# First turns of a decoder layer reordered: bounds of the first weights split between two engines, first rotation ahead, half of the output weights' low parts a turn later

## The chip, the core and the metric

The kernel runs on one core of a Trainium2 chip. The core has TensorE (matrix products), VectorE, ScalarE, GpSimd and SyncE, each with its own instruction queue, and 16 DMA engines. The metric is the device time of one execution in microseconds; the profiler records one execution with the start, duration and releaser of every instruction.

## The reference

One layer over 32 blocks of 128 rows and 1024 columns: self-attention, cross-attention to a context, and a quantised feed-forward part, each added to its input. The change concerns only how self-attention starts, so only this part is quoted:

```python
x = x + attn(layernorm(x), Wq, Wk, Wv, Wo)
def attn(x, Wq, Wk, Wv, Wo):           # here on blocks of t = 128 rows
    q, k, v = x @ Wq.T, x @ Wk.T, x @ Wv.T     # 32 query heads, 8 key and value heads of 32 columns
    q = q * cos + rotate_half(q) * sin
    k = k * cos + rotate_half(k) * sin
    scores = q @ k.T / sqrt(32), masked to the causal triangle
    return (softmax(scores) @ v) @ Wo.T
```

## The kernel before, in words

All large products are made from fp16 pairs: a float32 matrix is scaled by a power of two, its fp16 rounding is the high part, and what is left is the low part; three products (high by high, high by low, low by high) replace one float32 product. The power of two comes from a bound on the largest absolute value of the whole matrix. For the weights this is done once, at the start. The first weights (`in_qkv`, eight chunks of 128 rows by 1536 columns, one DMA each) are bounded per chunk into `chunk_max[:, 0, k]`, reduced to `wmax`, transposed by TensorE to spread the maximum over the partitions, and turned into the factor `wup` by `power(0)`. Then a ladder follows: ScalarE writes the high part of chunk k (`wqkv_hi`), VectorE the low part (`wqkv_lo`, line 888), TensorE nine products with it. The output weights (`in_o`, eight chunks of 1024 columns) go the same way: bounds on ScalarE (`output_bound`, line 567: the sum of absolute values of each row, gathered by the accumulator of the activation; the written copy goes to the unused `probt`), `output_max`, `output_spread`, `output_power`, then `output_high(k)` on ScalarE and `output_low(k)` on VectorE (line 905). High part k waits for low part k - 2.

Work on the blocks is pipelined in turns. In turn i, block i + 1 is normalised and transposed, block i is projected (`project_q`, `project_kv`) and its queries and keys are rotated (`rope_q`, `rope_k` on VectorE, `rope_sum` on GpSimd, `transpose_rope` on TensorE), block i - 1 goes through scores, mask, exponentials and sums (`masked_max`, `exps`, `invert_sums`, `normalise`, `transpose_prob`, `prob_out`), block i - 2 through `attend`, `at_out`, `at_low` and the output projection, and block i - 3 through the next normalisation. The context of block i is scaled and split beside this (`ctx_*`). The order on each engine is written out by hand in one function `run(i, ln, front, soft, back, post)` per engine; waits are on semaphores. Turns 0, 1 and 2 are unrolled ahead of a loop, so that tests such as `i == 1` put the one-time work on the output weights into them. In turn 0 only `begin` has projected; in turn 2 TensorE makes the first output projection, and before it waits for all low parts of the output weights and for both `at_low` of block 0:

```python
def output_projection(e, h, soft):
    if h == 0:
        if soft:
            pe.wait_ge(s_masked, 8 * (e + 1) + NJ + 2)
        if isinstance(e, int) and e == 0:
            pe.wait_ge(s_wolo, KC)
        pe.wait_ge(s_alo, 2 * e + 2)
```

SyncE issues all DMAs, in this order at the start: block 0, small weights, the eight first weight chunks, context 0, mask, cosine and sine, the eight output weight chunks, two vectors, block 1. Context 1 is loaded when `ctx_low(0)` is done.

## Time and profile before

| What | Value |
|---|---|
| Median of 3 runs | 2621.44 us (2616.79 to 2622.31) |
| Profiled execution | 2621.96 us, span 2620.2 us |
| TensorE busy | 2480.1 us, 95% of the span |
| VectorE busy | 2164.8 us, 83% |
| ScalarE busy | 1822.9 us, 70% |
| GpSimd busy | 1226.0 us, 47% |
| Mean granted TensorE clock | 0.979 of full |

The span is what the profiler saw from the first to the last instruction of the execution; the time has about 1.8 us more around it. Shares are means over the whole span, while the change touches only its first 145 us, so the page's totals say little about it: the rows further down are from that stretch.

### The profile page before, as it was taken

The page shows a single profiled execution, that of the slowest core. Times are in us where ns is not written, and L with a number is a line of the kernel's source. Part 1 is how long each engine was busy: PE and PEld are TensorE (multiplying, and loading weights), DVE is VectorE, ACT ScalarE, POOL GpSimd, SP SyncE. Part 2 cuts the span into 40 slices and gives each one's busy share as a digit, 9 for nine tenths or more (in the row PEclk, how much of TensorE's full clock was granted, in tenths as well). Part 3 has the DMA queues.
Part 4 walks back from the last instruction along what each step waited for, and adds up shares of the span by engine and source line. Part 5 has one row for each costly group of instructions (what it writes and reads, how often), then busy time and mean ns, then how long its engine had stood idle before and what let it go on. Part 6 is the DMA issues. An engine that isn't in the chain of part 4 may idle for free.

```text
span 2620.2 us, 55344 instructions
## 1 busy us (share of the span) xinstructions
PE 2480.1 (95%) x16918; PEld 1522.0 (58%) x17012; DVE 2164.8 (83%) x4289; ACT 1822.9 (70%) x4903; POOL 1226.0 (47%) x1032
## 2 busy tenths in 40 slices
PE   4899999999999999997899999999999999999994
PEld 2455555555555555553566666666666666666663
DVE  7877777777777777775699999999999999999984
ACT  3765566665566655664687887878878788887873
POOL 0434444444444444442355455554645545455552
PEclk7899999999999999998899999999999999999997
DMA  6122222222222222223311111111111111111110
GB/s 228 49 73 96 88 80 78 90 96 96 78 90 73 96 96 96 72 80 121 133 50 49 48 50 62 48 48 48 48 56 56 48 48 48 48 54 58 48 42 16
DMA packets 54257, 188.89 MB, mean 72 GB/s; under 512 B 6208, under 2 KB 7616, under 8 KB 54208
## 3 DMA queue, kind: packets, MB, share of 16 engines
q1 hardware_dynamic: 54208, 188.28, 20.7%
q8 instruction: 26, 0.43, 0.1%
q14 instruction: 23, 0.19, 0.0%
HBM read 121.11 MB, written 67.14 MB: 72 GB/s over the span
## 4 chain that ended last, share of the span: by engine, by line
PE 77%; DVE 10%; issue 7%; POOL 3%; ACT 2%; DMA 1%; POOLq 0%; DVEq 0%; SPq 0%; ACTq 0%
PE acc L920 12%; PE scores L1022 6%; PE acc L1022 6%; PE scores L920 6%; PE bk L2128 5%; PE scores L995 4%; PE scores L942 3%; PE bt L2071 3%; PE acc L1008 2%; PE bt L2060 2%; PE ba L2089 2%; PE ba L2110 2%; PE bu L2110 2%; DVE xb L1674 2%; PE bk L2031 2%
## 5 line engine op out<-in xcount | busy, mean ns | idle before, releaser
L421 ACT ACTIVATE prob<-prob,negmax 128x128 f32<-128x128 f32 x1024 | 396.2, 389 | 234.1 <-DVE negmax L590 234.1
L366 POOL TENSOR_TENSOR prob<-prob,rsum 128x512 f32<-128x512 f32 x256 | 318.5, 1264 | 512.8 <-DVE rsum L594 512.8
L1379 POOL TENSOR_TENSOR wqkv<-wqkv 128x512 f32<-128x512 f32 x256 | 272.8, 1066 | 344.2 <-DVE wqkv L1704 344.2
L920 PE MATMUL acc<-wqkv,xnt_hi 128*128 128x512 f16 x992 | 296.2, 380 | 0.0
L429 ACT COPY probt<-scores 128x512 f32<-128x512 f32 x256 | 147.4, 590 | 183.6 <-PE scores L995 183.6
L2128 PE MATMUL bk<-gm,qet 128*128 128x128 f32 x2048 | 239.3, 275 | 1.8 <-issue 1.2
L2128 PEld LDWEIGHTS bk<-gm,qet 128*128 128x128 f32 x2048 | 233.8, 192 | 2.3 <-issue 1.4
L1470 ACT COPY wqkv<-bt 128x512 f32<-128x512 f32 x256 | 151.5, 592 | 110.8 <-PE bt L2071 92.5
L1700 DVE TENSOR_REDUCE wqkv<-wqkv 128x8 f32<-128x512 f32 x256 | 170.8, 678 | 50.2 <-ACT wqkv L1483 49.9
L1383 POOL TENSOR_TENSOR wqkv<-wqkv 128x512 f16<-128x512 f32 x128 | 139.7, 1092 | 146.4 <-ACT wqkv L1476 146.4
L1483 ACT ACTIVATE wqkv<-wqkv,x_scale_q 128x512 f32<-128x512 f32 x256 | 188.2, 735 | 23.2 <-DVE wqkv L1693 23.2
L421 ACT ACTIVATION_READ_ACCUMULATOR prob<-prob,negmax 128x1 f32 x1024 | 192.5, 188 | 0.0
L586 DVE SCALAR_TENSOR_TENSOR prob<-scores,scale_s,mask_sb 128x512 f32<-128x512 f32 x256 | 189.6, 741 | 1.9 <-PE scores L942 1.9
L920 PE MATMUL acc<-wqkv,xnt_lo 128*128 128x512 f16 x496 | 188.1, 379 | 0.0
L590 DVE TENSOR_REDUCE negmax<-prob 128x4 f32<-128x512 f32 x256 | 175.6, 686 | 8.7
L920 PEld LDWEIGHTS acc<-wqkv,xnt_hi 128*128 128x128 f16 x992 | 92.0, 98 | 154.0 <-issue 27.3
L1683 DVE TENSOR_REDUCE wqkv<-bq 128x8 f32<-128x512 f32 x256 | 172.8, 675 | 9.1 <-PE bq L2017 9.0
L1693 DVE TENSOR_TENSOR wqkv<-bq,wqkv 128x512 f32<-128x512 f32 x256 | 174.4, 681 | 1.3
L1460 ACT ACTIVATE wqkv<-bk,wqkv 128x1024 f32<-128x1024 f32 x128 | 154.5, 1207 | 26.1 <-DVE wqkv L1718 25.7
L362 POOL TENSOR_TENSOR roped<-rope_a,rope_b 128x512 f32<-128x512 f32 (+1 forms) x96 | 107.7, 1122 | 138.6 <-DVE rope_b L605 136.4
L2071 PE MATMUL bt<-x_id,wqkv 128*128 128x128 f32 x1024 | 161.0, 281 | 9.7 <-ACT wqkv L1470 5.9
L1712 DVE TENSOR_REDUCE wqkv<-bk 128x1 f32<-128x1024 f32 x128 | 156.2, 1220 | 15.1 <-PE bk L2033 12.5
(228 smaller groups left out, 6548.3 us busy)
## 6 DMA issues: line engine op xcount, KB each, us to landing
cx_dram<-cx_out SPq DMA_DIRECT2D x32, 513.0 KB, 6.2
wqkv<-cx_dram SPq DMA_DIRECT2D x32, 513.0 KB, 3.5
xa<-x SPq DMA_DIRECT2D x32, 512.0 KB, 3.9
cx_in<-ctx SPq DMA_DIRECT2D x32, 512.0 KB, 4.5
xres<-x SPq DMA_DIRECT2D x32, 512.0 KB, 4.7
x_dram<-x SPq DMA_DIRECT2D x32, 512.0 KB, 2.9
xn_dram<-xn_all SPq DMA_DIRECT2D x32, 512.0 KB, 2.9
wqkv<-xn_dram SPq DMA_DIRECT2D x32, 512.0 KB, 4.4
```

What stands on the lines that cost most here:

```text
L366: nc.gpsimd.tensor_tensor(prob[:, k], prob[:, k], rsum[:, k].unsqueeze(2).to_broadcast([P, NG, P]), ALU.mult).then_inc(s_norm, 1)
L421: last = nc.scalar.activation(prob[:, k, g, :], prob[:, k, g, :], ACT.Exp, bias=negmax[:, k, g:g + 1], accum_out=psums[:, k, g:g + 1])
L586: nc.vector.scalar_tensor_tensor(prob[:, k], scores[:, j, :].rearrange("p (g t) -> p g t", g=NG), scale_s[:, 0:1], mask_sb[:, :].unsqueeze ...
L590: nc.vector.tensor_reduce(negmax[:, k, :], prob[:, k], AX.X, ALU.max, negate=True).then_inc(s_max, 1)
L920: last = nc.tensor.matmul(bank, a[:, k, :], w[:, k, lo:lo + BANK], start=(k == 0 and a is xnt_hi and w is wqkv_hi), stop=(k == KC - 1 and ...
L1022: last = nc.tensor.matmul(bank, a[:, k, :], w[:, k, h * BANK:(h + 1) * BANK], start=(k == 0 and a is at_hi and w is wo_hi), stop=(k == KC ...
L1379: nc.gpsimd.tensor_tensor(e, e, qinv[:, r, :].unsqueeze(2).to_broadcast([P, XH, XD]), ALU.mult).then_inc(S["q_norm"], 1)
L1483: nc.scalar.activation(qe[:, r, :], qe[:, r, :], ACT.Exp, scale=scale_q[:, 0:1]).then_inc(S["q_exp"], 1)
L1683: nc.vector.tensor_reduce(qmax[:, s % RING, :], bq[s % 2][:, :].rearrange("p (h d) -> p h d", d=XD), AX.X, ALU.max).then_inc(S["q_top"], 1)
L1693: nc.vector.tensor_tensor(qe[:, r, :].rearrange("p (h d) -> p h d", d=XD), bq[s % 2][:, :].rearrange("p (h d) -> p h d", d=XD), qmax[:, r, ...
L2071: last = nc.tensor.transpose(b_kt[:, q * P:(q + 1) * P], kexp[:, q, s * P:(s + 1) * P], id32[:, :])
L2128: last = nc.tensor.matmul(tail[h][:, (s % 4) * P:(s % 4 + 1) * P], qet[:, q, s * P:(s + 1) * P], gm[:, q, :], start=(q == 0), stop=(q == N ...
```

## The change

Five edits, on all engines but SyncE:

- ScalarE bounds chunks 1, 3, 5 and 7 of the first weights by the sum of absolute values (as it does with the output weights), after the transposed rows of block 0; VectorE keeps the maxima of chunks 0, 2, 4 and 6. The semaphore `s_osum` counts these four ahead of the eight of the output weights. The splits of two small weights move by one chunk.
- Turn 0 on VectorE is replaced. Context scales of block 0, statistics of block 1, and `ctx_low(0)` go to the end of `begin`, ahead of the first rotation; `begin_rotated` then rotates first, normalises the rows, and takes `output_max` and `output_power`, the latter moved here from turn 1.
- ScalarE bounds the output weights straight after the ladder (three, then `ctx_high(0)`, then five) and not between the copies of turn 0. GpSimd takes the power for block 1 in `begin`.
- TensorE's `output_spread` stands before the transposes of block 1, not after them.
- High parts and low parts 4 to 7 of the output weights are made in turn 2, not in turn 1. All four low parts stand ahead of `ctx_low(2)`.

```diff
--- before.py
+++ after.py
@@ -118,7 +118,9 @@
     swv = staging[:, 2 * XO:3 * XO].rearrange("p (q c) -> p q c", c=P)
     swo = staging[:, 3 * XO:4 * XO].rearrange("p (q c) -> p q c", c=P)
     chunk_max = sb("chunk_max", [P, 2, KC])
-    spill = probt[:, :, :].rearrange("p k t -> p (k t)").bitcast(FP16).rearrange("p (k t) -> p k t", t=E)
+    spill = probt[:, :, :].rearrange("p k t -> p (k t)").bitcast(FP16)
+    spill_o = spill.rearrange("p (k t) -> p k t", t=E)
+    spill_qkv = spill[:, 0:KC // 2 * NQKV].rearrange("p (k t) -> p k t", t=NQKV)
 
     xa = sb("xa", [P, E])
     xn = sb("xn", [P, E])
@@ -399,7 +401,7 @@
                 normalise(c, 6)
             if post:
                 xn2_low(g)
-            if ln:
+            if ln and not (isinstance(i, int) and i == 0):
                 rstd_pow(i + 1)
             if front:
                 rope_sum(i, 2, E, E + 256)
@@ -408,6 +410,7 @@
 
         def begin():
             rstd_pow(0)
+            rstd_pow(1)
 
         walk(pool, run, begin)
         late["gpsimd"] = run
@@ -489,21 +492,26 @@
                 exps(c, 3)
             if isinstance(i, int) and i == 1:
                 output_high(0)
+            if isinstance(i, int) and i == 2:
+                output_high(4)
             if soft:
                 exps(c, 4)
                 exps(c, 5)
             if isinstance(i, int) and i == 1:
                 output_high(1)
+            if isinstance(i, int) and i == 2:
+                output_high(5)
             if back:
                 at_out(e, 1)
             if soft:
                 exps(c, 6)
                 prob_out(c, 0)
-            if front:
+            if isinstance(i, int) and i == 2:
+                output_high(6)
+            if front and not (isinstance(i, int) and i == 0):
                 ctx_high(i)
-            if isinstance(i, int) and i == 0:
-                output_bound(0)
-                output_bound(1)
+            if isinstance(i, int) and i == 2:
+                output_high(7)
             if soft:
                 exps(c, 7)
                 prob_out(c, 1)
@@ -516,39 +524,23 @@
                 output_high(3)
             if front:
                 q_first_out(i)
-            if isinstance(i, int) and i == 0:
-                output_bound(2)
-                output_bound(3)
             if post:
                 xn2_high(g)
             if soft:
                 v_move(c)
                 prob_out(c, 4)
                 prob_out(c, 5)
-            if isinstance(i, int) and i == 1:
-                output_high(4)
             if front:
                 k_out(i)
                 v_out(i)
-            if isinstance(i, int) and i == 0:
-                output_bound(4)
-                output_bound(5)
-                output_bound(6)
-                output_bound(7)
             if soft:
                 prob_out(c, 6)
-            if isinstance(i, int) and i == 1:
-                output_high(5)
             if ln:
                 xnt_high(i + 1, 0)
             if soft:
                 prob_out(c, 7)
-            if isinstance(i, int) and i == 1:
-                output_high(6)
             if ln:
                 xnt_high(i + 1, 1)
-            if isinstance(i, int) and i == 1:
-                output_high(7)
 
         def begin():
             act.wait_ge(s_xpow, 1)
@@ -556,15 +548,25 @@
             nc.scalar.activation(shared["wk_hi"][:, :], swk, ACT.Identity, scale=small[:, 7:8]).then_inc(s_xwhi, 1)
             xnt_high(0, 0)
             xnt_high(0, 1)
+            for k in range(1, KC, 2):
+                act.wait_ge(s_w[k], 16)
+                nc.scalar.activation(spill_qkv[:, k // 2, :], in_qkv[k], ACT.Abs,
+                                     accum_out=chunk_max[:, 0, k:k + 1]).then_inc(s_osum, 1)
             act.wait_ge(s_pow, 1)
             for k in range(KC):
                 if k > 1:
                     act.wait_ge(s_wlo, k - 1)
                 nc.scalar.activation(wqkv_hi[:, k, :], in_qkv[k], ACT.Identity, scale=wup[:, 0:1]).then_inc(s_whi, 1)
+            for k in range(3):
+                output_bound(k)
+            ctx_high(0)
+            for k in range(3, KC):
+                output_bound(k)
 
         def output_bound(k):
             act.wait_ge(s_wo_in, 16 * KC)
-            nc.scalar.activation(spill[:, k, :], in_o[k], ACT.Abs, accum_out=chunk_max[:, 1, k:k + 1]).then_inc(s_osum, 1)
+            act.wait_ge(s_osum, KC // 2)
+            nc.scalar.activation(spill_o[:, k, :], in_o[k], ACT.Abs, accum_out=chunk_max[:, 1, k:k + 1]).then_inc(s_osum, 1)
 
         def output_high(k):
             if k == 0:
@@ -728,14 +730,15 @@
                                            xres[:, cols], ALU.mult, ALU.add).then_inc(s_x1, 1)
 
         def run(i, ln, front, soft, back, post):
+            if isinstance(i, int) and i == 0:
+                begin_rotated()
+                return
             c, e, g = i - 1, i - 2, i - 3
             if front:
                 ctx_all(i)
             if soft:
                 masked_max(c, 0)
                 masked_max(c, 1)
-            if isinstance(i, int) and i == 1:
-                output_power()
             if soft:
                 masked_max(c, 2)
                 masked_max(c, 3)
@@ -758,6 +761,8 @@
                 masked_max(c, 6)
             if isinstance(i, int) and i == 1:
                 output_low(0)
+            if isinstance(i, int) and i == 2:
+                output_low(4)
             if post:
                 ln2_scale(g)
             if soft:
@@ -767,17 +772,23 @@
                 rope_q(i, 0)
             if isinstance(i, int) and i == 1:
                 output_low(1)
+            if isinstance(i, int) and i == 2:
+                output_low(5)
             if front:
                 ctx_up(i)
                 rope_q(i, 1)
             if back:
                 at_low(e, 0)
+            if isinstance(i, int) and i == 2:
+                output_low(6)
             if soft:
                 invert_sums(c, 4)
                 invert_sums(c, 5)
                 invert_sums(c, 6)
             if isinstance(i, int) and i == 1:
                 output_low(2)
+            if isinstance(i, int) and i == 2:
+                output_low(7)
             if front:
                 ctx_low(i)
             if back:
@@ -796,28 +807,17 @@
             if ln:
                 ln_scale(i + 1)
                 ln_rows(i + 1)
-            if isinstance(i, int) and i == 1:
-                output_low(4)
             if back:
                 residual(e, 0)
             if front:
                 q_second_out(i)
-            if isinstance(i, int) and i == 1:
-                output_low(5)
-            if isinstance(i, int) and i == 0:
-                after()
-                output_max()
             if ln:
                 ctx_max(i + 1)
                 xnt_low(i + 1, 0)
-            if isinstance(i, int) and i == 1:
-                output_low(6)
             if back:
                 residual(e, 1)
             if ln:
                 xnt_low(i + 1, 1)
-            if isinstance(i, int) and i == 1:
-                output_low(7)
 
         done = [0]
 
@@ -855,9 +855,10 @@
             nc.vector.tensor_scalar(shared["scale_q"][:, :], small[:, 4:5], 1.0 / (LN_UP * W_UP), None, ALU.mult)
             nc.vector.tensor_scalar(shared["scale_k"][:, :], small[:, 5:6], 1.0 / W_UP, None, ALU.mult)
             for k in range(KC):
-                dve.wait_ge(s_w[k], 16)
-                nc.vector.tensor_reduce(chunk_max[:, 0, k:k + 1], in_qkv[k], AX.X, ALU.max,
-                                        apply_absolute_value=True).then_inc(s_chunk, 1)
+                if k % 2 == 0:
+                    dve.wait_ge(s_w[k], 16)
+                    nc.vector.tensor_reduce(chunk_max[:, 0, k:k + 1], in_qkv[k], AX.X, ALU.max,
+                                            apply_absolute_value=True).then_inc(s_chunk, 1)
                 if k == 0:
                     dve.wait_ge(s_u, 1)
                     for half in range(2):
@@ -868,14 +869,16 @@
                 if k == 2:
                     xnt_low(0, 0)
                     xnt_low(0, 1)
-                if k == 3:
+                if k == 4:
                     dve.wait_ge(s_xwhi, 2)
                     then_next(nc.vector.scalar_tensor_tensor(shared["wq_lo"][:, :], swq, small[:, 6:7], shared["wq_hi"][:, :],
                                                              ALU.mult, ALU.subtract))
-                if k == 4:
+                if k == 6:
                     then_next(nc.vector.scalar_tensor_tensor(shared["wk_lo"][:, :], swk, small[:, 7:8], shared["wk_hi"][:, :],
                                                              ALU.mult, ALU.subtract))
-            dve.wait_ge(s_chunk, KC)
+            dve.wait_ge(s_chunk, KC // 2)
+            dve.sem_inc(s_passed, 1)
+            dve.wait_ge(s_osum, KC // 2)
             nc.vector.tensor_reduce(wmax[:, 0:1], chunk_max[:, 0, :], AX.X, ALU.max).then_inc(s_wmax, 1)
             dve.wait_ge(s_tab, 48)
             for src, up in ((cos_in, cos_up), (sin_in, sin_up)):
@@ -889,6 +892,27 @@
                                                ALU.mult, ALU.subtract).then_inc(s_wlo, 1)
             nc.vector.tensor_scalar(scale_s[:, 0:1], wpow[:, 0:1], DH ** -0.5 / QK_UP ** 2, wpow[:, 0:1],
                                     ALU.mult, ALU.mult)
+            ctx_all(0)
+            ctx_power(0)
+            ln_statistics(1)
+            ctx_down(0)
+            ln_moments(1)
+            ctx_up(0)
+            ln_scale(1)
+            ctx_low(0)
+
+        def begin_rotated():
+            rope_q(0, 0)
+            rope_q(0, 1)
+            rope_k(0)
+            ln_rows(1)
+            ctx_max(1)
+            output_max()
+            q_second_out(0)
+            output_power()
+            xnt_low(1, 0)
+            xnt_low(1, 1)
+            after()
 
         def output_power():
             dve.wait_ge(s_wspread, 2)
@@ -897,7 +921,7 @@
                                            ALU.mult, ALU.mult)
 
         def output_max():
-            dve.wait_ge(s_osum, KC)
+            dve.wait_ge(s_osum, KC // 2 + KC)
             nc.vector.tensor_reduce(wmax[:, 1:2], chunk_max[:, 1, :], AX.X, ALU.max).then_inc(s_wmax, 1)
 
         def output_low(k):
@@ -1060,6 +1084,8 @@
                 transpose_prob(c, 6)
             if front:
                 transpose_rope(i, 2)
+            if isinstance(i, int) and i == 0:
+                output_spread()
             if ln:
                 transpose_xn(i + 1, 0, front)
             if soft:
@@ -1068,8 +1094,6 @@
                 transpose_xn(i + 1, 1, front)
             if back:
                 output_projection(e, 1, soft)
-            if isinstance(i, int) and i == 0:
-                output_spread()
             if ln:
                 spread_max(i + 1)
```

## Rows read from the trace of the kernel before

**Rows 1.** Stretches: length; busy PE, PEld, DVE, ACT, POOL; clock, DMA share, GB/s.
```profile
40.00:41.00 1.00, 1.00 (x6) 0.39 (x5) 1.00 (x2) 0.84 (x2) 0.00 (x0) 0.85 0.00 0
...
105.10:142.70 37.60, 37.60 (x256) 20.38 (x255) 27.07 (x56) 21.66 (x82) 13.26 (x12) 0.95 0.09 29
142.70:178.66 35.96, 35.96 (x256) 19.55 (x255) 27.56 (x60) 22.07 (x82) 16.31 (x14) 1.00 0.26 89
```

**Rows 2.** Chain of waits in order of time, 0 to 145: start, us, what.
```profile
63.89 2.28 ACT probt L567 x5
...
68.07 2.07 PE scores L942 x32
...
99.53 2.06 DVE wo L905
...
105.10 2.02 PE scores L942 x32
...
129.40 5.18 PE scores L1022 x24
```

**Rows 3.** DMA issues of the eight first weight chunks: durations, then time to landing.
```profile
L315 SPq DMA_DIRECT2D wqkv<-wqkv_t x8: 432/486/568, 3.7 to 7.4; - x8
...
DMA to landing us min/median/max: 6.5/11.3/16.0
```

**Rows 4.** The same for the sine table.
```profile
L318 SPq DMA_DIRECT2D sin_in<-sin_signed x1: 2808/2808/2808, 9.5 to 9.5; - x1
...
DMA to landing us min/median/max: 16.0/16.0/16.0
```

**Rows 5.** ScalarE: timeline ahead of the ladder, then the source line of the bounds.
```profile
31.93 3.04 ACT L563 ACTIVATE wqkv<-wqkv,wup 128x1536 f16<-128x1536 f32 x2 [17.29 <-DVE wup L836]
...
L567 ACT ACTIVATE probt<-wo x8: 1041/1048/1057, 55.9 to 65.0; 128x1024 f16<-128x1024 f32 x8
L567 ACT ACTIVATION_READ_ACCUMULATOR probt<-wo x8: 187/191/202, 56.9 to 66.0; 128x1 f32 x8
```

**Rows 6.** VectorE timeline, 12 to 68: start, us, operation, idle ahead of it.
```profile
12.48 1.74 DVE L859 TENSOR_REDUCE chunk_max<-wqkv 128x1 f32<-128x1536 f32 x1
...
25.01 5.07 DVE L859 TENSOR_REDUCE chunk_max<-wqkv 128x1 f32<-128x1536 f32 x3
...
33.54 13.93 DVE L888 SCALAR_TENSOR_TENSOR wqkv<-wqkv,wup 128x1536 f16<-128x1536 f32 x8 [0.39 <-ACT wqkv L563]
...
53.27 0.69 DVE L602 TENSOR_TENSOR rope_a<-acc,cos_up 128x512 f32<-128x512 f32 x1 [5.10 <-PE acc L1097]
...
59.98 1.15 DVE L649 TENSOR_SCALAR xn<-xa,moments,rstd 128x1024 f32<-128x1024 f32 x1
...
66.27 1.21 DVE L659 TENSOR_REDUCE cmax<-cx_in 128x1 f32<-128x1024 f32 x1
```

**Rows 7.** GpSimd timeline, first two sums of the rotation.
```profile
54.70 1.27 POOL L362 TENSOR_TENSOR roped<-rope_a,rope_b 128x512 f32<-128x512 f32 x1 [47.95 <-DVE rope_b L605]
56.14 2.30 POOL L362 TENSOR_TENSOR roped<-rope_a,rope_b 128x512 f32<-128x512 f32 x1 [0.17 <-DVE rope_b L605]
```

**Rows 8.** TensorE timeline, 61 to 105.
```profile
61.19 1.97 PE L985 MATMUL acc<-x_id,xn 128*128 128x128 f32 x8
...
75.48 0.38 PE L920 MATMUL acc<-wqkv,xnt_lo 128*128 128x512 f16 x1
...
99.11 0.69 PE L966 MATMUL acc<-x_id,roped 128*128 128x128 f32 x2 [3.75 <-POOL roped L362]
...
104.65 0.45 PE L973 MATMUL acc<-x_id,cmax 128*128 128x128 f32 x1 [1.23 <-DVE cmax L659]
```

**Rows 9.** VectorE timeline of turn 2: after the wait for scores, and second at_low.
```profile
115.30 0.75 DVE L586 SCALAR_TENSOR_TENSOR prob<-scores,scale_s,mask_sb 128x512 f32<-128x512 f32 x1 [0.17 <-PE scores L942]
...
126.09 0.68 DVE L625 TENSOR_TENSOR at_lo<-acc,at_hi 128x512 f16<-128x512 f32 x1
```

**Rows 10.** Source line of the output weights' low parts: min, median, max of eight.
```profile
L905 DVE SCALAR_TENSOR_TENSOR wo<-wo,wup x8: 1270/1275/2055, 81.7 to 106.8; 128x1024 f16<-128x1024 f32 x8
```

## The prediction

> **What bounds the kernel now.** I read the stretches first. A turn of the steady loop (142.70 to 178.66) is 35.96 us with TensorE busy for all of it at full clock; the last turn before the loop, turn 2 (105.10 to 142.70), is 37.60 us, TensorE again busy throughout, but at a mean clock of 0.95 [rows 1]. So nothing that VectorE, ScalarE or GpSimd gain after 105.10 can shorten the kernel, while anything that they lose can, once their slack is gone. All gain must come from before 105.10. There the chain of waits alternates between engines: chunk maxima on VectorE up to 30.1 [rows 6], ScalarE's bounds of the output weights up to 66.17, the first scores at 68.07, VectorE's low parts of the output weights at 99.53 (2.06 us), the second scores at 105.10 [rows 2]. Every microsecond taken off this chain comes off the span, because the steady loop then merely starts earlier. The change touches three stretches that end there, and puts work into turn 2, where TensorE waits for nobody today.
>
> **A. First weights' bounds (0 to 30 us).** VectorE reduces eight chunks of 1536 columns, 1.69 us each (three in 5.07), and is occupied without a gap from 12.48 to 30.1, where the reduction over the chunks follows [rows 6]. The change gives chunks 1, 3, 5, 7 to ScalarE, which idles 17.29 us ahead of 31.93 [rows 5]. VectorE's list shrinks by 4 x 1.69 = 6.8 us and would end at 23.4. ScalarE's price for one chunk: 1.52 us (two of that size in 3.04) and a read of the accumulator of 0.19, which overlaps a little [rows 5]: 1.7 us. Free from 14.6, it needs chunk 7, issued at 7.4 and landing 16.0 us later, at 23.4 [rows 3]; chunks 1, 3 and 5 are done by then, since the first landed at 3.7 + 6.5 = 10.2 and the eight are 13.2 / 7 = 1.9 us apart [rows 3]. So the last bound ends at 25.1, and the reduction starts near 25.2: **4.9 us** saved. Behind it stand the cosine and sine tables: issued at 9.47, landed at 25.5 [rows 4]; their two scalings fit into TensorE's transpose of the maximum, so they cost nothing at 25.2, and would bind only if the bounds came earlier. Ends: 6.7 (all data early; excluded here by the landing) and 4.0 (no overlap of the accumulator reads, one wait more). The ladder of high and low parts keeps its pace: TensorE, not VectorE's 13.93 us, ends last, and rotation starts 53.27 - 4.9 = 48.4 [rows 6].
>
> **B. First rotation first (53.27 to 68.07).** Context scaling, statistics of the next block and ScalarE's eight bounds go ahead of the rotation. On VectorE they fall into the gap between the end of the ladder (33.54 + 13.93 = 47.5) and 53.27 [rows 6]. Shifted by A: ladder ends 42.5; statistics 1.2 and ten small operations of 0.1 to 0.2 give the scales at 45.1; ctx_high on ScalarE, where three bounds of 1.04 [rows 5] stand ahead from 40.8 to 43.9, then runs to 46.2 and ctx_low (1.3) to 47.5, under 48.4. ScalarE ends its other five bounds at 46.2 + 5.2 = 51.4. What is left after 48.4, with 0 = start of rotation: first sum on GpSimd starts at 1.43 and takes 1.27 [rows 7]; the second took 2.30 because ctx_low, in flight, was in its way; that is gone, so 1.27, to 4.0; key rotation meanwhile; the normalised rows finish some 0.65 after GpSimd (in the row, 1.15 with the sum of 0.72 beside them) 4.6; context maximum 1.14 [rows 6], 5.8; reduction of the bounds 0.1; TensorE's transpose of it 0.45 + latency, 6.5; eight transposes 1.97 [rows 8], 8.4; the last 0.2, scores at 8.6. Before it was 68.07 - 53.27 = 14.8: **6.2 us** saved. Ends: 4.5 (the rows blocked once more by the third sum, the bounds of ScalarE late) and 7.5 (transposes at full clock).
>
> **C. Turn 1 (68.07 to 105.10).** VectorE loses the power of the output weights (moved into turn 0, beside TensorE's transposes) and four low parts; ScalarE loses four high parts. The early part hardly moves: TensorE's first projection ends at 75.86 anyway [rows 8] and the second scores started at 76.27, so only 0.4 of the 1.2 us of the power shows; the third low part still waits for a high part behind the exponentials. Late in the turn the low part at 99.53 [rows 2] and the next one, 1.19 of pitch [rows 10], are on the chain. Without them the next to bind is TensorE's own queue: from 99.11 it has rotation 0.55, rows 1.0, probabilities 1.0, rows 1.0, maximum 0.4 (four transposes at half the price of eight, 1.97), end at 103.0; with 0.3 of shift from above 102.7, where 104.65 + 0.45 = 105.1 was [rows 8]. **2.4 us** saved; ends 1.2 and 3.6.
>
> **D. Turn 2, what the deferral costs.** High parts 4 to 7 enter ScalarE's list and low parts 4 to 7 VectorE's list, all four low parts ahead of ctx_low and of the second at_low; the first output projection waits for both the eighth low part and the second at_low. Now VectorE works from 115.30, when the second scores allow it, without a gap until at_low ends at 126.77 [rows 9], and TensorE takes it at 129.40 [rows 2]: slack 2.6. A low part costs 1.19 of pitch (1.27 busy) and 2.06 when GpSimd is in the way [rows 10]. 4 x 1.19 = 4.8, less 2.6: 2.1 us at least. Low parts 6, 7 and ctx_low now meet GpSimd's second sum and the normalisations 4 and 5; I charge two collisions of 2.06 - 1.27 = 0.8: **3.7** late; ends 2.1 (no collision) and 5.9 (three, each a whole GpSimd instruction of 1.27). ScalarE is late too (exps 7 and the second probability copy by 3.4, which holds the fourth transpose of probabilities to about 129), but that lies inside the same wait. It is a loss for good: TensorE has no later slack to win it back. I take 3.6, a round value between the two countings.
>
> That GpSimd and VectorE hold each other up is in the rows: a sum of 512 columns is 1.27 us alone and 2.30 when it starts 0.1 after ctx_low [rows 7]; a low part 1.27 against 2.06 [rows 10]. The Trainium skill ("SBUF — State Buffer", section "Who interferes with whom", and the section on its two sides) says that the two share a port pair under an exclusive lock, taken for a whole instruction by a VectorE operation with two SBUF inputs. By that rule, the trace agrees, and the change would pay three full waits instead of two part ones, some 1.5 us more than my D.
>
> **Clock.** The first dense stretch starts at 35.5, behind the first low part (33.54 and 1.8 [rows 6]), and the granted clock rises from half at 40.3 (0.85 in 40 to 41); turn 2's mean of 0.95 over 37.60 us is 2 x 0.05 x 37.60 = 3.8 us at half [rows 1]. So half clock lasts some 3.5 to 5 us in each of three ramps (they begin at 35.5, 68.1 and 105.1), each microsecond costing 0.5: plus or minus 0.7 a ramp, taken as no change.
>
> **Sum.** 4.9 + 6.2 + 2.4 - 3.6 = 9.9 us. The profiled execution took 2621.96 (span 2620.2 and 1.8 around it): 2612.1. The median shown, 2621.44, is 0.5 below it: **2611.6**.
>
> **Rivals.**
> *Deferral free:* the low parts fit, D near 0 to 1: gain 13, 2608.5. For it: VectorE is busy only 27.07 of the 37.60 us of turn 2 [rows 1]. Against: its idle lies after 130, not ahead of 126.77.
> *Deferral dear:* collisions on all, and TensorE's wait so long that its clock falls and ramps again (3.8 to 4.8 us at half, 1.9 to 2.4): D = 5.9 + 2.4 at most, usually 6: gain 7.5 to 5, 2614 to 2616.5.
> *First bounds not shortened:* ScalarE's accumulating pass slow, or the tables late: A near 0.5, gain 5.5, 2616.
> *Other side, slower:* at 129.40 TensorE idles 3.6 us; after the 3.75 us idle ahead of 99.11 it came back at half clock (the maximum's single transpose still takes 0.45) [rows 8]. If it fell in turn 2 and stayed at half, every microsecond of the 13.3 us left of the turn and of turn 3 costs half of itself in lost work. It takes over 2 x 9.9 = 20 us at half clock to eat the gain, 30 us to be slower by 0.2%: 2627. Against: the longest half-clock stretch of dense work is 4.8 us, and here transposes break up the idle.
> *The change does nothing:* some wait I have not seen restores 68.07 or 105.10: 2620.
> The Trainium skill ("TensorE: Matmul & The Clock Gate", part on the clock gate) has the throttled state as the default that activity releases; the row of 40 to 41 agrees, and it would give only one ramp more, some 2 us.
>
> **Chances.** Forecast (gain 8 to 12) 0.55; deferral free 0.16; dear 0.14 (of it 0.03 within 0.2%); first bounds not shortened 0.08 (0.06 within); slower 0.03; nothing 0.04. About 0.2%, 5.2 us, is what a measurement of this kernel can tell from no change; its three runs lie 5.5 us apart. Faster 0.84, within 0.13, slower 0.03. Range: the free case to the start of the dear one, widened by the ramps and the scatter of runs: 2605.5 to 2616.5.
>
> **What would show it.** A: the reduction over the chunks near 25.2, waiting for ScalarE. B: first scores near 57. C: 32 us from first to second scores. D: TensorE idle before the first output projection with VectorE's at_low as releaser, turn 2 of 40 to 41 us from scores to scores; steady turns 35.95. Wrong would be: a reduction past 28, scores after 60, or an idle in turn 2 above 6 us.

## The result and the profile after

The changed kernel takes 2606.33 us (median of five runs, 2602.46 to 2607.47), the kernel before, timed beside it, 2618.01 (2616.79 to 2622.31). The ratio is 0.9946, 95% interval 0.9935 to 0.9956: 14.1 us faster, between 11.5 and 17.0. (The two medians alone lie 11.7 us apart; the ratio goes by all five times of each kernel.) The prediction had said 9.9 us faster and 2611.6. Its range in microseconds, 2605.5 to 2616.5, holds the median, but its gain lies below the whole interval: the sign was right and the size was not. The profiled execution took 2607.2 us with a span of 2605.3, 14.9 less than before.

The page of the changed kernel, busy time by engine and the clock by fortieths of the span:

```profile
PE 2490.3 (96%) x17012; PEld 1519.0 (58%) x17012; DVE 2159.2 (83%) x4285; ACT 1827.7 (70%) x4911; POOL 1226.4 (47%) x1032
...
PEclk8999999999999999998999999999999999999997
```

The chain of waits of the changed kernel (start, us, what), to be read against [rows 2]:

```profile
7.61 15.80 DMA wqkv<-wqkv_t
23.43 1.58 ACT probt L553 x2
25.04 0.17 DVE wmax L882
...
49.95 3.68 POOL roped L364 x3
...
54.82 1.70 PE acc L1009 x8
...
89.83 1.43 PE scores L966 x32
...
113.36 1.98 DVE cx_out L685
115.34 0.61 DVE at_lo L627
...
116.09 5.34 PE scores L1046 x24
...
129.56 1.10 PE scores L966 x32
```

Until 23.43 the chain is now a DMA: ScalarE waits for chunk 7. The reduction over the chunks follows at 25.04, first scores at 56.57, second at 89.83, and in turn 2 something new stands on the chain: ctx_low and the second at_low of VectorE, ahead of the output projection at 116.09, where [rows 2] had TensorE alone. Four marks make the account (the first and third are the start of VectorE's rotation and the scores of each turn):

| Mark | before | after | earlier by | this stretch | forecast |
|---|---|---|---|---|---|
| rotation of turn 0 (A) | 53.27 | 48.52 | 4.75 | +4.75 | +4.9 |
| first scores (B) | 68.07 | 56.57 | 11.50 | +6.75 | +6.2 |
| second scores (C, turn 1) | 105.10 | 89.83 | 15.27 | +3.77 | +2.4 |
| loop, third scores (D, turn 2) | 142.70 | 129.56 | 13.14 | -2.13 | -3.6 |
| end of the span | 2620.2 | 2605.3 | 14.9 | +1.76 | 0 |

The stretches of the changed kernel (length; busy PE, PEld, DVE, ACT, POOL; granted clock, DMA share, GB/s):

```profile
55.00:56.00 1.00, 1.00 (x7) 1.00 (x6) 0.83 (x6) 0.28 (x2) 0.00 (x0) 0.50 0.80 332
56.00:57.00 1.00, 1.00 (x19) 0.79 (x20) 0.72 (x2) 0.75 (x2) 0.00 (x0) 0.82 0.16 62
57.00:58.00 1.00, 0.76 (x29) 0.57 (x22) 0.86 (x4) 0.19 (x1) 0.00 (x0) 1.00 0.03 8
89.83:129.56 39.73, 36.98 (x255) 19.73 (x255) 30.77 (x57) 25.74 (x86) 15.41 (x12) 0.99 0.13 41
129.56:165.50 35.94, 35.94 (x255) 19.50 (x255) 27.54 (x60) 22.06 (x82) 16.30 (x14) 1.00 0.27 89
```

Against [rows 1]: the clock is at full (2.4 GHz, 1.00) from 56.4, before the first scores, and has a mean of 0.99 in turn 2, which had 0.95. Turn 2 is 39.73 us, of which TensorE is busy 36.98, so it idles 2.75; it was 37.60 and all busy. A loop turn is 35.94, as before.

### The profile page after: what moved, and what is told of

It is laid out like the page before. It is cut to its first block, busy times and chain, and to the rows that moved or that the text cites. A ratio compares the mean times of both kernels' runs of the same rounds, so it can differ in the third digit from the quotient of the medians.

```text
span 2605.3 us, 55450 instructions
## 1 busy us (share of the span) xinstructions
PE 2490.3 (96%) x17012; PEld 1519.0 (58%) x17012; DVE 2159.2 (83%) x4285; ACT 1827.7 (70%) x4911; POOL 1226.4 (47%) x1032
## 4 chain that ended last, share of the span: by engine, by line
PE 77%; DVE 9%; issue 6%; POOL 3%; ACT 2%; DMA 1%; SPq 0%; DVEq 0%; POOLq 0%; ACTq 0%
PE acc L944 12%; PE scores L1046 6%; PE acc L1046 6%; PE scores L944 6%; PE bk L2152 5%; PE scores L1019 4%; PE scores L966 3%; PE bt L2095 3%; PE acc L1032 2%; PE bt L2084 2%; PE ba L2113 2%; PE bu L2134 2%; PE ba L2134 2%; DVE xb L1698 2%; PE bk L2055 2%
## 5 line engine op out<-in xcount | busy, mean ns | idle before, releaser
L1513 ACT COPY qet<-bt 128x512 f32<-128x512 f32 x256 | 148.6, 580 | 15.0 <-PE bt L2084 15.0
```

## The experiments

Eleven more kernels and the changed kernel once more, each profiled once and timed five times or more beside the kernel before. A ramp is a stretch at half clock at the start of dense work. Marks and ramps are from the profiles, where single steps can be told to 0.1 us; the times scatter by 5 us from run to run. "Half" is how long the clock stays at half (1.2 GHz) behind a turn's scores, from rows of 1 us like those above.

| Kernel | first scores | half | turn 1 | half | turn 2 | loop from | ratio (interval) |
|---|---|---|---|---|---|---|---|
| before | 68.0 | 3.0 | 37.0 | 3.5 | 37.6 | 142.6 | |
| after | 56.6 | 0 | 33.2 | 0.7 | 39.7 | 129.5 | 0.9946 (0.9935 to 0.9956) |
| after_again | 57.0 | 3.2 | 34.2 | 0 | 39.4 | 130.6 | 0.9953 (0.9939 to 0.9967) |
| a_only | 62.6 | 6.0 | 38.0 | 5.5 | 38.5 | 139.1 | 0.9978 (0.9969 to 0.9987) |
| defer_only | 67.8 | 6.0 | 35.7 | 1.0 | 39.8 | 143.4 | 0.9998 (0.9989 to 1.0007) |
| nodefer | 55.4 | 1.6 | 35.9 | 3.2 | 37.5 | 128.7 | 0.9947 (0.9933 to 0.9960) |
| b_fill | 68.1 | 3.1 | 37.0 | 3.7 | 37.7 | 142.7 | 0.9996 (0.9986 to 1.0005) |
| b_fill2 | 68.2 | 0 | 36.1 | 5.1 | 38.3 | 142.6 | 0.9996 (0.9987 to 1.0005) |
| nodefer_fill | 56.3 | 2.3 | 36.2 | 3.7 | 37.7 | 130.2 | 0.9944 (0.9930 to 0.9957) |
| nodefer_fill2 | 55.9 | 2.0 | 36.0 | 0 | 36.7 | 128.7 | 0.9956 (0.9943 to 0.9970) |
| fine | 56.0 | 2.0 | 33.8 | 2.4 | 39.3 | 129.0 | 0.9943 (0.9929 to 0.9956) |
| a_fill | 55.4 | 0.7 | 33.1 | 1.7 | 40.2 | 128.7 | 0.9953 (0.9940 to 0.9967) |
| early_fine | 56.4 | 0 | 30.6 | 0 | 38.2 | 125.2 | 0.9934 (0.9921 to 0.9948) |
| early_fine_fill | 56.0 | 0.5 | 30.5 | 0 | 38.2 | 124.7 | 0.9933 (0.9920 to 0.9947) |

**a_only.** The kernel before with part A.

```diff
+            for k in range(1, KC, 2):
+                act.wait_ge(s_w[k], 16)
+                nc.scalar.activation(spill_qkv[:, k // 2, :], in_qkv[k], ACT.Abs, ...
-            dve.wait_ge(s_chunk, KC)
+            dve.wait_ge(s_chunk, KC // 2)
+            dve.wait_ge(s_osum, KC // 2)
```

> The kernel before with only the split of the first weights' bounds (ScalarE takes chunks 1, 3, 5, 7). Both theories: the reduction over the chunks starts near 25.0 and the rotation near 48.5, 4.8 us earlier, and everything behind keeps its distances: span 2615.4, time 4.8 us under before. If the rest of the measured gain (turn 0, turn 1) were in fact a late effect of this part, the gain would be 8 or more.

The reduction started at 25.08, rotation at 47.84, first scores 5.4 us earlier; 5.8 us faster (3.4 to 8.1). The 4.8 expected lies within the interval, the 8 or more of the rival only at its edge. Its turns are 1.0 us longer each than before: nothing of them was changed, but the clock stayed at half for 6.0 and 5.5 us in place of 3.0 and 3.5. This was the first sign that the ramps are no constant.

**nodefer** and **defer_only.** The changed kernel without the deferral, and the kernel before with the deferral and nothing else. The cut is abridged: each call stands for those of all four parts.

```diff
-            if isinstance(i, int) and i == 2:
-                output_high(4)          # to 7, and output_low(4) to (7)
+            if isinstance(i, int) and i == 1:
+                output_high(4)          # defer_only the other way round
```

> The changed kernel with high and low parts 4 to 7 back in turn 1. Theory that the deferral costs more in turn 2 (3.6 us) than it gives in turn 1 (2.3 us): turn 1 takes 35.5 to 36 us from scores to scores, turn 2 36 to 37.6 depending on the clock, second turn ends 1 to 2 us earlier than in the changed kernel (129.6): 2604. Rival, that the deferral is what made the gain larger than forecast: turn 1 37 us, turn 2 37.6, loop begins at 131.5 or later, time 2 us over the changed kernel.

> The kernel before with only the deferral of high and low parts 4 to 7 to turn 2. Same theory: first scores at 68.07 as before, second scores 2.0 to 3.5 earlier (102 to 103), turn 2 39.7 (full clock) to 41.2 us (ramp as before), loop start 142.2 to 143.5 where it was 142.7, time within 1 us of before. Rival: the gain of the change came from here, loop start at 140 or less, 2.5 us faster.

nodefer is as fast as the changed kernel, defer_only as slow as the one before. In the marks the exchange is plain. Taking off 0.33 us of turn 1 for each microsecond at half (the slope of before, a_only and b_fill2, whose turn 1 is the same code: 37.0, 38.0 and 36.1 at 3.0, 6.0 and 0), turn 1 is 33.1 with the deferral and 35.4 without where turn 0 is the new one, and 33.7 and 36.0 where it is the old one: 2.3 us either way. Taking off 0.5 in turn 2, where TensorE is the bound, turn 2 is 39.3 or 39.4 in all four kernels with it (after, after_again, defer_only, a_fill) and 35.8 in the six without it that began it at half clock: 3.5 us. At equal ramps the deferral costs 1.2 us more than it gives. Yet nodefer is no faster than the changed kernel, and its ramps are longer: the clock comes next. (Where turn 2 begins at full clock the cost is smaller: see nodefer_fill2.)

**b_fill** and **b_fill2.** The kernel before with extra products in TensorE's idle ahead of the first scores.

```diff
             if isinstance(i, int) and i == 0:
+                for _ in range(8):      # b_fill2: 12 here and 3 behind output_spread()
+                    nc.tensor.matmul(scores[:, 1, :], wqkv_hi[:, 0, 0:P], wqkv_hi[:, 0, 0:BANK], ...)
                 output_spread()
```

> The kernel before with eight extra products of TensorE, results unused, in its idle of 3.3 us ahead of the transpose of the output weights' bound in turn 0. Nothing else moves. Theory that the unforeseen part of the gain is the clock, raised because TensorE's idle ahead of the first scores is gone: the clock is at full when the first scores start, they take 1.1 us in place of 2.07, turn 1 is 1.0 to 1.5 us shorter (35.5 to 36), time 1 to 1.5 us under before. Rival, that clock ramps fall by chance: first scores 2.07 us, turn 1 37.0, time as before.

> The kernel before with 15 extra products of TensorE, results unused: 12 ahead of the transpose of the output weights' bound and 3 behind it, so that TensorE has no idle left ahead of the first scores (eight of them left 1.0 and 0.8 us idle, and the clock fell again at 67.9). Theory of the clock: first scores 1.1 us in place of 2.07, turn 1 35.5 us in place of 37.0, second scores near 103.6. Rival, chance: first scores 2.07, turn 1 37.0.

b_fill missed its expectation and settles nothing: the clock rose at 64.4, during the products, so that they ended early, TensorE idled 1.0 and 0.8 us behind them, and the clock was at half again from 67.8. b_fill2 left no such gap. TensorE's timeline of b_fill2:

```profile
61.57 1.97 PE L985 MATMUL acc<-x_id,xn 128*128 128x128 f32 x8
63.33 3.59 PE L1073 MATMUL scores<-wqkv 128*128 128x512 f16 x12
...
68.24 1.17 PE L942 MATMUL scores<-kt,qt 32*128 32x128 f32 x32
```

The scores take 1.17 us and not 2.09, turn 1 is 36.1 us in place of 37.0. So with TensorE's idle of 3.3 us ahead of the bound's transpose filled, the clock is up at the first scores, and that is worth 0.9 us of turn 1 (this is one profile). Turn 2 lost 0.7 in its own, longer ramp, and the time did not move, where 1 to 1.5 us had been expected of b_fill.

**after_again.** The changed kernel a second time.

> The changed kernel once more, as the yardstick for the others of this call and for the scatter of the clock's ramps. Both theories: reduction over the chunks at 25.0, gain 12 to 16 us. If the clock is raised ahead of the first scores by the change, turn 1 is again near 33.3 us with scores at 1.1 to 1.9 us; if that was chance, half clock lasts 3 us or more behind the first scores and turn 1 takes 34 to 35 us.

Same code, other ramps. TensorE's timeline of the first scores, changed kernel, and the same in its second profile:

```profile
56.55 1.17 PE L966 MATMUL scores<-kt,qt 32*128 32x128 f32 x32
```

```profile
56.96 2.09 PE L966 MATMUL scores<-kt,qt 32*128 32x128 f32 x32
```

Half clock lasted 3.2 us behind the first scores here and 0 in the first profile; turn 1 took 34.2 and 33.2. By the expectation above that is the mark of chance: behind the first scores the same code can give as long a ramp as the kernel before (3.0), and 1.0 us of the first profile's turn 1 is luck. On average something is left: behind the first scores half clock lasts 3.0, 3.1, 6.0 and 6.0 us in the four kernels with the old turn 0 and its idle, mean 4.5, and 0 to 3.2, mean 1.4, in the nine profiles with the new one. Three microseconds less, at 0.33: 1.0 us. These are means over single profiles of kernels that differ elsewhere, and the two groups touch at 3.0 to 3.2, so the size is an estimate. Behind the second scores it is 3.2 to 5.5, mean 4.1, in the six kernels without the deferral (nodefer_fill2, whose clock never fell, left out), and 0 to 2.4, mean 0.8, in the seven with it: at 0.5, 1.6 us. Here the groups are apart: counted from its fall in turn 1, the clock was at half for 10.2 to 13.6 us in those six, and for 3.4 to 6.8 us in the five of the seven where it fell at all.

**nodefer_fill** and **nodefer_fill2.** Does TensorE's idle in turn 1 cause that? nodefer with extra products in turn 1 (abridged, the loops alone):

```diff
+                for _ in range(1):      # ahead of transpose_xn(2, 1); fill2: 8
+                for _ in range(2):      # ahead of spread_max(2); fill2: 7, and 14 ahead of transpose_rope(1, 2)
```

> The changed kernel with parts 4 to 7 back in turn 1 and three extra products of TensorE, results unused, in its two idles (0.6 and 1.23 us) ahead of the second scores. Theory that these idles keep the clock at half into turn 2 where the deferral, which closes them, lets it rise earlier: half clock lasts 0 to 2 us behind the second scores in place of 3.2 to 5.5 in the four kernels without deferral, turn 2 takes 35.9 to 36.9 us in place of 37.5 to 38.5. Rival, chance: half clock of 3 us or more, turn 2 of 37.5.

> As nodefer_fill, but with 14 extra products in the idle of 3.75 us of turn 1 and 8 and 7 in the two idles behind it (each 0.22 us at full clock, 0.43 at half), so that TensorE has next to no idle from the probabilities of turn 1 to the second scores. Theory that the idles of turn 1 are what drops the clock and holds it at half into turn 2: it does not fall, turn 2 takes 35.9 us in place of 37.5 (the other kernels without deferral: 3.2 to 5.5 us of half clock behind the second scores), loop start 127 to 128. Rival, that only the phase of the clock's changes decides: half clock of 2 us or more behind the second scores again, turn 2 of 37 us or more. Should the products be late they delay the second scores by up to 2 us, which the length of turn 1 would show.

Three products into the short idles did nothing: 3.7 us of half clock. With the long idle filled too, TensorE's timeline of nodefer_fill2 reads:

```profile
82.16 3.19 PE L1087 MATMUL scores<-wqkv 128*128 128x512 f16 x14
86.07 0.44 PE L990 MATMUL acc<-x_id,roped 128*128 128x128 f32 x2 [0.73 <-POOL roped L364]
...
90.24 1.67 PE L1105 MATMUL scores<-wqkv 128*128 128x512 f16 x7
...
91.95 1.17 PE L966 MATMUL scores<-kt,qt 32*128 32x128 f32 x32
```

The idle of 3.75 us [rows 8] is 0.73, the clock never falls, the scores take 1.17. Turn 2 is 36.7, not the 35.9 expected: at full clock the first projection is done before VectorE's masks, which start behind the low parts, and the turn's next scores come 8.15 us after its first (7.39 in after_again). So filling the idles of turn 1 keeps the clock up, and a full clock is worth 0.8 to 1.8 us of turn 2. That is less than 0.5 for each microsecond at half, and it changes the price of the deferral: with no half clock at all, turn 2 is 39.4 us with it (after_again) and 36.7 without, 2.7 us and not 3.5, against 2.3 gained in turn 1.

The changed kernel has the same long idle, and behind it no other:

```profile
86.14 0.69 PE L990 MATMUL acc<-x_id,roped 128*128 128x128 f32 x2 [3.75 <-POOL roped L364]
```

Why with the deferral the clock then rises 3 to 6 us after TensorE resumes (3.2 in after_again, 6.0 in fine), and in the kernels with small idles behind the long one only after 9 to 11.5, was not settled: three products, with 0.17 and 0.39 us of idle left, did not change it.

**fine.** The changed kernel with the wait of turn 2 split and ctx_low(2) behind the second at_low.

```diff
-                pe.wait_ge(s_wolo, KC) ; pe.wait_ge(s_alo, 2 * e + 2)      # e == 0; abridged
+                    if k % NG == 0: pe.wait_ge(s_alo, k // NG + 1)         # in the loop over k
+                    pe.wait_ge(s_wolo, k + 1)
```

> The changed kernel with two edits in turn 2: ctx_low of block 2 behind the second at_low on VectorE, and the first output projection waits for low part k only ahead of its k-th products and for the second at_low only ahead of its fifth. Theory that the 3.5 us lost in turn 2 are VectorE's list up to the second at_low: at_low ends 2.0 us earlier (113.9 where it was 115.95), TensorE's wait ahead of the projection (1.06) goes, turn 2 takes 37.5 to 38.3 in place of 39.7, gain 1.5 to 2.2 over the changed kernel. Rival, that the late exponentials and copies on ScalarE or GpSimd's normalisations hold TensorE by themselves: turn 2 stays over 39 us.

VectorE's timeline of turn 2 in the changed kernel, and then of fine:

```profile
98.71 0.75 DVE L588 SCALAR_TENSOR_TENSOR prob<-scores,scale_s,mask_sb 128x512 f32<-128x512 f32 x1 [0.45 <-PE scores L966]
...
110.05 1.92 DVE L929 SCALAR_TENSOR_TENSOR wo<-wo,wup 128x1024 f16<-128x1024 f32 x1
...
112.11 1.25 DVE L929 SCALAR_TENSOR_TENSOR wo<-wo,wup 128x1024 f16<-128x1024 f32 x1
113.28 2.06 DVE L685 SCALAR_TENSOR_TENSOR cx_out<-cx_in,cup,cx_out 128x1024 f16<-128x1024 f32 x1
115.27 0.68 DVE L627 TENSOR_TENSOR at_lo<-acc,at_hi 128x512 f16<-128x512 f32 x1
```

```profile
112.88 1.25 DVE L931 SCALAR_TENSOR_TENSOR wo<-wo,wup 128x1024 f16<-128x1024 f32 x1
114.05 0.68 DVE L627 TENSOR_TENSOR at_lo<-acc,at_hi 128x512 f16<-128x512 f32 x1
114.65 1.46 DVE L685 SCALAR_TENSOR_TENSOR cx_out<-cx_in,cup,cx_out 128x1024 f16<-128x1024 f32 x1
```

And TensorE's waits of turn 2 in the changed kernel:

```profile
112.63 0.66 PE L1019 MATMUL scores<-x_id,prob 128*128 128x128 f32 x4 [1.01 <-ACT probt L432]
...
114.41 0.63 PE L1019 MATMUL scores<-x_id,prob 128*128 128x128 f32 x4 [0.68 <-POOL prob L368]
116.09 0.59 PE L1046 MATMUL scores<-wo,at_hi 128*128 128x512 f16 x2 [1.06 <-DVE at_lo L627]
```

In fine the last of these waits is gone. Turn 2, less 0.5 of its half clock, falls from 39.3 to 38.1, by its 1.06 us and a little more. As it ran it was 39.3, where 37.5 to 38.3 was expected, for its clock was at half for 2.4 us; at_low ended at 114.7, 1.2 us earlier and not 2.0, and the time is that of the changed kernel within the intervals. What stays, 1.01 for a copy of ScalarE and 0.68 for a normalisation of GpSimd, is in fine as it was: the rival's share, now measured. In VectorE's rows the collisions are as charged, two of them: low part 6 at 1.92 and ctx_low at 2.06, low part 7 at 1.25.

**a_fill.** The changed kernel with ten extra products ahead of the ladder and ten behind it.

> The changed kernel with ten extra products of TensorE, results unused, ahead of the ladder (TensorE idles 4.7 us there), and ten behind it (2.4 us of idle). Theory of the clock: the ladder starts at full or nearly full clock, its end and the rotation come 1.2 us earlier (then ctx_low on VectorE, 47.3, binds; 48.5 before) and the transposes of turn 0 cost half: first scores near 54.5 in place of 56.55, gain 1.5 to 2.5 over the changed kernel. Rival, clock no matter: first scores at 56.5 and no gain, or a loss of up to 1 where the extra products are in the way.

TensorE's timeline at the ladder, then VectorE's at the rotation:

```profile
25.53 3.93 PE L1118 MATMUL scores<-x_wq_hi 128*128 128x512 f16 x10
30.44 0.38 PE L1124 MATMUL acc<-wqkv,xnt_hi 128*128 128x512 f16 x1 [0.98 <-DVE wqkv L891]
```

```profile
46.06 1.28 DVE L685 SCALAR_TENSOR_TENSOR cx_out<-cx_in,cup,cx_out 128x1024 f16<-128x1024 f32 x1 [0.58 <-ACT cx_out L475]
47.26 0.68 DVE L604 TENSOR_TENSOR rope_a<-acc,cos_up 128x512 f32<-128x512 f32 x1
```

The ladder runs at full clock and is done at 46.1; then ctx_low on VectorE, up to 47.3, binds, as expected: part B has put it in front of the rotation, and this is where that would cost. First scores 55.4 (54.5 was expected), 1.1 to 1.6 us earlier than in the changed kernel; turn 2 was 0.4 to 0.8 longer, and no gain is left in the time.

**early_fine** and **early_fine_fill.** fine with high part 2 made in ScalarE's idle ahead of ctx_high; and with a_fill's products.

```diff
                 prob_out(c, 0)
+            if isinstance(i, int) and i == 1:
+                output_high(2)
...
                 prob_out(c, 1)
-            if isinstance(i, int) and i == 1:
-                output_high(2)
```

> The changed kernel with the finer waits and the later ctx_low in turn 2, and with high part 2 of turn 1 made in ScalarE's idle ahead of ctx_high (1.07 us) and not behind the eighth exponentials. Theory: VectorE's idle of 2.87 us ahead of low part 2 goes, of which GpSimd's normalisations give back some: turn 1 takes 1 to 2.4 us less (at full clock 31 to 32.3), turn 2 38.1 plus ramp, 3 us faster than the changed kernel: 2603. Rival: GpSimd's normalisations then bind (turn 1 32.5 or more) and only the 1.3 us of turn 2 are left.

> As early_fine, with ten extra products of TensorE ahead of the ladder and ten behind it. Rotation at 47.3, first scores near 55.4, then as early_fine: loop start near 126, 1 us under early_fine: 2602.

Stretches of early_fine, turns 1 and 2:

```profile
56.38:87.01 30.63, 25.21 (x189) 14.34 (x188) 29.35 (x56) 24.77 (x84) 16.20 (x12) 1.00 0.16 43
87.01:125.20 38.19, 36.50 (x252) 19.43 (x252) 30.10 (x57) 25.50 (x86) 15.38 (x12) 1.00 0.14 50
```

Turn 1 is 30.6 us where 33.1 was the best before, and the clock does not fall in it at all. The long idle has become a short one, with no extra products in turn 1:

```profile
83.97 0.44 PE L992 MATMUL acc<-x_id,roped 128*128 128x128 f32 x2 [1.70 <-POOL roped L364]
```

Together with nodefer_fill2 this makes the long idle the likely reason for the fall of the clock in turn 1. The loop starts at 125.2, 4.3 us earlier than in the changed kernel, and the time is 17.3 us under before (13.6 to 20.7): the lowest ratios, with early_fine_fill beside it (loop at 124.7, the same time). Their intervals overlap that of the changed kernel, so that they are faster than it is shown by the marks and not by the times.

## Why the prediction was off

**A held.** Reduction at 25.04 (25.2), ScalarE waiting for the DMA as said. That is 5.07 us earlier; 0.3 of it was lost again in the ladder, at half clock for 5.5 us and not 4.8. This ramp scatters too: in the seven profiles whose code is the same up to the rotation, it starts between 47.2 and 48.8, so that 4.75 is one draw. ScalarE's timeline of the changed kernel:

```profile
19.66 1.48 ACT L553 ACTIVATE probt<-wqkv 128x1536 f16<-128x1536 f32 x1 [2.05 <-DMA wqkv<-wqkv_t]
...
23.43 1.48 ACT L553 ACTIVATE probt<-wqkv 128x1536 f16<-128x1536 f32 x1 [2.19 <-DMA wqkv<-wqkv_t]
24.82 0.19 ACT L553 ACTIVATION_READ_ACCUMULATOR probt<-wqkv 128x1 f32 x1
```

Chunk 7 at 23.4, 1.6 us for its bound; the tables came at 25.4 and cost nothing.

**B held and was 0.5 short.** First scores came 8.05 us after the rotation, not 8.6. The clock gave only 0.1 of it: in after_again, where it rose behind the scores, it was 8.15. The rest is small overcharges: the eight transposes hold TensorE for 1.70 us, where 1.97 in [rows 8] is their duration with the last one's tail, and VectorE came to the reduction of the bounds 5.6 us after the rotation and not 5.8. The chain ran through GpSimd's third sum and not through the context maximum, which was done 0.2 us before TensorE was free. Everything put ahead of the rotation was hidden (ctx_low ended at 47.3, rotation could start at 48.5).

**C held and was 0.5 short.** At equal clock turn 1 lost 2.9 us (2.8 in after_again, whose ramp is that of before): 2.3 by the deferral, measured against nodefer, and 0.6 that is left. The power, for which I had 0.4, is its likely source: between the first and the second scores of the turn, where it stood, the time fell from 8.27 (before) to 7.88 (after_again) at 3.0 and 3.2 us of half clock, and from 7.33 (b_fill2) to 6.70 (after) with none. The "32 us from first to second scores" of my signs was a slip: my own sum gives 37.0 less 2.4, 34.6, and it was 33.3.

**D held in size but not in its path.** At equal ramps it is 3.5 us against 3.6, with two collisions as charged (a third, low part 7 at 1.25, did not come). But I had put all of it into one wait ahead of the projection, with ScalarE's lateness inside it. TensorE idled 2.75 us in three places, for ScalarE 1.01, for GpSimd 0.68 and only 1.06 for VectorE's at_low, and taking the last away gave 1.2 back (fine). The other 0.8 stands in no wait that the profile shows. So that the size agrees is in part luck, and at full clock it would be 2.7 (nodefer_fill2).

**The step that failed is "Clock", and in it "taken as no change".** I gave every ramp 3.5 to 5 us at half and took it as unchanged, give or take 0.7; the profiles show 0 to 6. It does not cancel, because what stands ahead of a ramp was itself changed. The idle of 3.3 us ahead of the first scores, which part B removed and of which the sum had only the time saved, also held the clock down (b_fill2); and turn 2 begins with less half clock in the kernels with the deferral, whose TensorE has no gap behind the long idle (why that matters is open). Worth 1.0 and 1.6 us on the means above. The sum at equal clock is 4.75 + 6.75 + 2.9 - 3.5 = 10.9, with the ramps 13.5; the two timings gave 14.1 and 12.3. In the pair of profiles of the table the ramps are 3.0 and 2.8 us shorter, 1.0 and 1.4 us: 13.3 against the 13.14 measured at the loop. Part of this is luck, as after_again had no shorter ramp behind the first scores, and its loop began 12.1 us earlier than before. The split between D and the clock of turn 2 is one of two: with the clock put right first, it gives 0.9 there (37.6 to 36.7) and the deferral costs 2.7.

**The rest is scatter.** From the third scores to the end of the span the 14 profiles lie between 2474.1 and 2477.6 us, before at 2477.6 and after at 2475.8, with no order by kernel. So 1.8 of the 14.9 us of the two spans can be put down to no edit. The same scatter is in the absolute number: before was 2621.44 in the runs shown and 2618.01 in those beside the change.

**The rivals.** The deferral free: no (3.5, and 2.7 where no half clock is left). Dear, with a fall of the clock: no, the waits of turn 2 are 1.01, 0.68 and 1.06 with transposes between them, and the clock stayed at 1.00. First bounds not shortened: no. The clock staying low in turn 2: the opposite came. I had given the clock a rival on the slow side only, and none on the fast one.

## What to carry to other kernels

Where work is moved and an idle of TensorE ahead of a dense stretch, such as the 3.3 and 3.75 us here, appears or goes, put the ramp into the sum, with a sign and a wide margin: here it was an estimated 2.6 of 13.5 us. Then deferring work of one engine into a stretch that another bounds is free only up to the first one's slack at the waits behind it, and such a wait can be split: four low parts fitted neither turn, but a wait per chunk and one high part moved into an idle of 1 us gave more than the deferral did. And read the expected gain against the same run-to-run scatter as the measured one; stage marks in two profiles tell steps of 0.1 us where the times tell 3, but a mark carries all the ramps ahead of it.

## What the hardware showed beside this

The same code gave 0 and 3.2 us of half clock behind the same scores in two profiles: marks behind a ramp are to be compared only with the ramp beside them. Half clock cost 0.5 us per microsecond only where TensorE is the bound (turn 2), and there only while it hid no other wait: from 3.2 us of half clock (nodefer) to none (nodefer_fill2), turn 2 gained 0.7. In turn 1, which alternates between engines, it cost 0.33. With eight extra products in a gap the clock rose in time, and with idles of 1.0 and 0.8 us behind them it was at half again at the scores (b_fill); with 15 and 0.2 us of idle it stayed up (b_fill2).
